# Layer 2 of the experts: both halves of the weights in one 512-column matmul, bias and gate split between ScalarE and VectorE

## The diff under test

The low half and the high half of w2 become one tensor, w2s[:, 2, ...]. In layer 2 the high half of the hidden rows is multiplied with both in one matmul of 512 columns, which fills the whole bank: columns 0 to 255 hold the sum with the high weights, 256 to 511 the sum with the low weights. The low half of the hidden rows is multiplied with the high weights in a second, 256-column matmul into columns 0 to 255. The two halves of the bank are then added by VectorE: y holds gate times bias, written by ScalarE during layer 1, and VectorE adds gate times the right half, and then gate times the left half. TensorE waits for y_ready of the tile two before in place of y_taken. The load of the next b2 waits for ScalarE's reads in place of VectorE's.

```diff
-        w2s = [sb(f"w2s{i}", [P, MT * D], f32r) for i in range(2)]
+        w2s = sb("w2s", [P, 2, MT * D], f32r)
...
 # loads
-                tally.next(y_taken, ST)
+                tally.next(b2_gated, ST)
                 load_b2(e)
...
 # ScalarE
+            def gate_b2(n):
+
+                if n == 0:
+                    tally.next(list_kept)
+                    tally.next(b2_in, 16)
+                act.activation(y[:, n, :], b2c[:, :], ACT.Copy, scale=gate_now[:, n:n + 1])\
+                   .then_inc(b2_gated, 1)
...
                     if 3 <= k < 3 + PIECES:
                         split_w2(k - 3)
+                    if k >= 2 * MT - ST // 2:
+                        for n in (0, 1):
+                            gate_b2(2 * (k - (2 * MT - ST // 2)) + n)
...
 # TensorE
-                    tally.wait(y_taken, tally.add(y_taken) - 2)
+                    tally.wait(y_ready, tally.add(y_ready) - 2)
                     for m in range(MT):
-                        for i, (a, b) in enumerate(SPLITS):
-                            last = pe.matmul(YB[n % 2][:, 0:D], hid[a][:, m, n * P:(n + 1) * P],
-                                             w2s[b][:, m * D:(m + 1) * D],
-                                             start=(m == 0 and i == 0), stop=(m == MT - 1 and i == 2))
+                        at_end = m == MT - 1
+                        for wide in (False, True) if at_end else (True, False):
+                            if wide:
+                                last = pe.matmul(YB[n % 2][:, :].rearrange("p (a d) -> p a d", a=2),
+                                                 hid[0][:, m, n * P:(n + 1) * P],
+                                                 w2s[:, :, m * D:(m + 1) * D],
+                                                 start=(m == 0), stop=at_end)
+                            else:
+                                pe.matmul(YB[n % 2][:, 0:D], hid[1][:, m, n * P:(n + 1) * P],
+                                          w2s[:, 0, m * D:(m + 1) * D], start=False, stop=False)
                     last.then_inc(y_full, 1)
...
 # VectorE
-                step(dve.tensor_copy(gate_now[:, :], gate_next[:, :]))
-                settle()
+                dve.tensor_copy(gate_now[:, :], gate_next[:, :]).then_inc(list_kept, 1)
...
                     if n == 0:
-                        tally.next(b2_in, 16)
+                        tally.next(list_kept)
+                    tally.next(b2_gated)
                     tally.next(y_full)
-                    dve.tensor_tensor(y[:, n, :], YB[n % 2][:, 0:D], b2c[:, :], ALU.add)\
-                       .then_inc(y_taken, 1)
+                    step(dve.scalar_tensor_tensor(y[:, n, :], YB[n % 2][:, D:2 * D], gate_now[:, n:n + 1],
+                                                  y[:, n, :], ALU.mult, ALU.add))
                     if has_next and n < PIECES // 2:
...
-                    tally.next(y_taken)
-                    dve.tensor_scalar(y[:, n, :], y[:, n, :], gate_now[:, n:n + 1], None, ALU.mult)\
-                       .then_inc(y_ready, 1)
+                    settle()
+                    dve.scalar_tensor_tensor(y[:, n, :], YB[n % 2][:, 0:D], gate_now[:, n:n + 1],
+                                             y[:, n, :], ALU.mult, ALU.add).then_inc(y_ready, 1)
```

More of the change, by code:

```diff
@@ L45 @@
 FIRST_LOADS, LATE_LOADS = 6, 5
-EXPERT_STEPS = 19
+EXPERT_STEPS = 26
 PIECES = 8
@@ L418, in build_kernel @@
         y_full = sem("y_full")
-        y_taken = sem("y_taken")
+        list_kept = sem("list_kept")
+        b2_gated = sem("b2_gated")
         y_ready = sem("y_ready")
@@ L442, in build_kernel @@
             xhi_ready: 4, xlo_ready: 4, hidden_full: 2 * MT, gelu_done: 2 * MT,
-            hid_ready: 2 * MT, y_full: ST, y_taken: ST, y_ready: ST, scattered: 16 * ST,
+            hid_ready: 2 * MT, y_full: ST, list_kept: 1, b2_gated: ST, y_ready: ST, scattered: 16 * ST,
             carried: 1 + ST, dve_step: EXPERT_STEPS,
@@ L882, in split_w2 @@
                 n = MT * D // PIECES
-                act.activation(w2s[0][:, i * n:(i + 1) * n], w2raw[:, i * n:(i + 1) * n],
+                act.activation(w2s[:, 0, i * n:(i + 1) * n], w2raw[:, i * n:(i + 1) * n],
                                ACT.Copy).then_inc(w2hi_ready, 1)
+            def gate_b2(n):
[4 more added lines that the diff above has]
+                   .then_inc(b2_gated, 1)
             def split_x(g, turned=None):
@@ L1456, in low_w, with w1_halves, w2_halves @@
                 cols = slice(i * n, (i + 1) * n)
-                dve.tensor_tensor(halves[1][:, cols], raw[:, cols], halves[0][:, cols].bitcast(f32),
-                                  ALU.subtract).then_inc(lo_ready, 1)
+                hi, lo = halves(cols)
+                dve.tensor_tensor(lo, raw[:, cols], hi.bitcast(f32), ALU.subtract)\
+                   .then_inc(lo_ready, 1)
+            def w1_halves(cols):
+                return w1s[0][:, cols], w1s[1][:, cols]
+            def w2_halves(cols):
+                return w2s[:, 0, cols], w2s[:, 1, cols]
             over_t = [P, NE, NT]
@@ L1772, in expert @@
                     if 4 <= k < 4 + PIECES:
-                        low_w(k - 4, w2raw, w2s, w2hi_ready, w2lo_ready)
+                        low_w(k - 4, w2raw, w2_halves, w2hi_ready, w2lo_ready)
                     settle()
@@ L1785, in expert @@
                     if n == 0:
-                        tally.next(b2_in, 16)
+                        tally.next(list_kept)
+                    tally.next(b2_gated)
                     tally.next(y_full)
-                    dve.tensor_tensor(y[:, n, :], YB[n % 2][:, 0:D], b2c[:, :], ALU.add)\
-                       .then_inc(y_taken, 1)
+                    step(dve.scalar_tensor_tensor(y[:, n, :], YB[n % 2][:, D:2 * D], gate_now[:, n:n + 1],
+                                                  y[:, n, :], ALU.mult, ALU.add))
                     if has_next and n < PIECES // 2:
                         for i in (2 * n, 2 * n + 1):
-                            low_w(i, w1raw, w1s, w1hi_ready, w1lo_ready)
-                    tally.next(y_taken)
-                    dve.tensor_scalar(y[:, n, :], y[:, n, :], gate_now[:, n:n + 1], None, ALU.mult)\
-                       .then_inc(y_ready, 1)
+                            low_w(i, w1raw, w1_halves, w1hi_ready, w1lo_ready)
+                    settle()
+                    dve.scalar_tensor_tensor(y[:, n, :], YB[n % 2][:, 0:D], gate_now[:, n:n + 1],
+                                             y[:, n, :], ALU.mult, ALU.add).then_inc(y_ready, 1)
                     if has_next and 3 <= n < 7:
```

## The computation

```python
x = x + xattn(layernorm(x), ctx)            # 16 heads, 154 context rows
xt = layernorm(x).reshape(4096, 256)
scores = softmax(xt @ Wr)                   # 8 experts
G, idx = top_k(scores.T, 1024)
X_in = xt[idx]                              # 8 x 1024 x 256
h = gelu(X_in @ W1 + b1)                    # 8 x 1024 x 1024
X_e = h @ W2 + b2                           # 8 x 1024 x 256
out = zeros.at[idx].add(G[..., None] * X_e)
x = x + out
```

## The kernel as it stood

| | before |
|---|---|
| time, median of 3 runs | 784.85 us (782.77 to 786.72) |
| profiled execution's own time | 783.07 us |
| its span in the profile | 780.7 us |
| PE busy | 702.0 us, 90% |
| PEld busy | 508.0 us, 65% |
| DVE busy | 591.2 us, 76% |
| ACT busy | 370.4 us, 47% |
| POOL busy | 403.9 us, 52% |

### Its profile

The page is one execution under the profiler, slowest core; times in us unless marked ns, Lnnn a source line. Parts: engine busy times, 40 slices in busy tenths (PEclk is TensorE's granted clock), DMA queues, the critical chain, the costliest instruction groups (busy, mean ns, idle before and its releaser), DMA issues.

```text
span 780.7 us, 13724 instructions
## 1 busy us (share of the span) xinstructions
PE 702.0 (90%) x4464; PEld 508.0 (65%) x4464; DVE 591.2 (76%) x1293; ACT 370.4 (47%) x715; POOL 403.9 (52%) x434
## 2 busy tenths in 40 slices
PE   4689999899989989720699999999999999999996
PEld 3344445444544524520379889798897988979896
DVE  4856888877787775768896886968869688696661
ACT  3257586667757678244052351533515235152430
POOL 1045575758566676220618537285372854728215
PEclk9579999999999999655599999999999999999999
DMA  8553455357253660400305424354242543425203
GB/s 222 131 135 102 100 139 150 111 146 204 78 130 97 168 206 10 136 7 0 109 1 128 95 89 61 74 128 94 94 59 68 131 91 99 57 68 134 34 10 45
DMA packets 58696, 76.93 MB, mean 99 GB/s; under 512 B 7168, under 2 KB 46080, under 8 KB 58624
## 3 DMA queue, kind: packets, MB, share of 16 engines
q1 hardware_dynamic: 46368, 59.64, 27.7%
q0 software_dynamic: 12288, 16.79, 12.6%
HBM read 38.12 MB, written 16.78 MB: 70 GB/s over the span
## 4 chain that ended last, share of the span: by engine, by line
PE 77%; DVE 13%; POOL 4%; issue 3%; ACT 1%; DMA 1%; SPq 0%; DVEq 0%; POOLq 0%; ACTq 0%
PE bank L1275 23%; PE bank L1291 23%; PE bank L984 5%; PE bank L1003 5%; PE bank L1021 3%; PE bank L1017 3%; PE bank L968 3%; PE bank L1026 3%; DVE copies L1625 2%; DVE maxes L1398 2%; PE bank L1254 2%; PE bank L1041 2%; PE bank L955 1%; DVE kst L1364 1%; POOL sq L1853 1%
## 5 line engine op out<-in xcount | busy, mean ns | idle before, releaser
L1291 PE MATMUL bank<-w2s,hid 128*128 128x256 f32 x1536 | 192.2, 285 | 0.0
L1275 PE MATMUL bank<-xt,w1s 128*128 128x512 f32 x768 | 188.6, 401 | 1.5 <-DVE xt L1763 1.5
L1291 PEld LDWEIGHTS bank<-w2s,hid 128*128 128x128 f32 x1536 | 187.0, 192 | 0.7
L1853 POOL TENSOR_TENSOR sq<-ex 128x512 f32<-128x512 f32 x128 | 140.3, 1112 | 89.0 <-ACT ex L720 88.5
L1275 PEld LDWEIGHTS bank<-xt,w1s 128*128 128x128 f32 x768 | 143.0, 190 | 32.8 <-issue 1.9
L900 ACT ACTIVATE hact<-bank,b1c 128x512 f32<-128x512 f32 x128 | 88.2, 689 | 103.5 <-PE bank L1275 103.5
L1398 DVE TENSOR_REDUCE maxes<-bank 128x3 f32<-128x462 f32 (+1 forms) x192 | 102.1, 581 | 24.5 <-PE bank L984 23.9
L1938 POOL TENSOR_TENSOR carrier<-carrier 128x1 f32<-128x1 f32 x72 | 32.3, 448 | 157.9 <-DVE tok_next L1740 105.0
L1958 POOL DMA_INDIRECT out_dram<-y,tok_now x64 | 105.6, 1650 | 14.4 <-issue 9.8
L1775 DVE TENSOR_TENSOR hid<-hact,hid 128x512 fp32r<-128x512 f32 x128 | 109.3, 854 | 2.2
L890 ACT ACTIVATE xt<-bank 128x512 fp32r<-128x512 f32 x32 | 19.0, 598 | 143.6 <-PE bank L1254 143.6
(11 more groups left out here) (189 smaller groups left out, 889.7 us busy)
## 6 DMA issues: line engine op xcount, KB each, us to landing
qs<-qhi SPq DMA_DIRECT2D x64, 128.0 KB, 2.5
w1raw<-w_dram SPq DMA_DIRECT2D x8, 1024.0 KB, 8.0
w2raw<-w_dram SPq DMA_DIRECT2D x8, 1024.0 KB, 5.6
ks<-kst SPq DMA_DIRECT2D x96, 48.0 KB, 1.9
xc<-x_dram SPq DMA_DIRECT2D x8, 512.0 KB, 3.8
qs<-qlo SPq DMA_DIRECT2D x32, 128.0 KB, 2.5
xr<-x_dram SPq DMA_DIRECT2D x8, 512.0 KB, 5.5
out_dram<-x SPq DMA_DIRECT2D x8, 512.0 KB, 5.6
```

The lines of the kernel that those rows point to most:

```text
L1275: last = pe.matmul(HIDB[k % 4][:, :], w1s[a][:, at:at + P], xt[b][:, d, h * CT:(h + 1) * CT], start=(i == 0 and d == 0), stop=(i == 2 and ...
L1291: last = pe.matmul(YB[n % 2][:, 0:D], hid[a][:, m, n * P:(n + 1) * P], w2s[b][:, m * D:(m + 1) * D], start=(m == 0 and i == 0), stop=(m == ...
L1853: pool.tensor_tensor(sq[:, (quad % 2) * 4 + 2 * i + part, :], e, e, ALU.mult)\
```

## Measured

Run time stayed within half a per cent, down by 0.34%.

| | before | after |
|---|---|---|
| time, median of 20 runs each | 783.72 us (782.17 to 786.91) | 780.45 us (778.03 to 783.32) |
| ratio to before | | 0.9966, 95% interval 0.9953 to 0.9979 |
| profiled execution's own time | 783.07 us | 782.53 us |
| its span | 780.7 us | 780.7 us |
| first VectorE read of a layer 2 bank to the last | 357.0 us | 353.4 us |

A forecast was written before the change was run, and what follows sets the result against it. The prediction took TensorE's own pace to bound the expert part. From 784.85 us it took 5 us for the merged matmuls and added 0.1 us for the last tile's second add: 780.0 us, range 775.0 to 784.0.

The forecast's parts named there:

- the kind that was given 0.34: Whole kernel: a time within 0.5% of the kernel before, chance 0.34.
- What bounds the part: Expert part: TensorE's own pace sets the end; the change helps only by what it takes from that pace.
- What a merged matmul saves: Layer 2: three narrow matmuls, 360 ns, become one wide and one narrow, 353 ns; 3.6 us less, 5 us taken.
- The allowance: Finished matmul groups: if each carries some 60 ns fixed cost, 12 ns a triple are saved, 6.1 us in all.
- a cost of each instruction: Layer 2 on TensorE: streamed columns stay the same; only the cost per instruction falls.
- VectorE: harmless: Layer 2 tiles: two adds near 0.43 us, 0.1 us more; idle 0.42 us in transposition tiles falls to about 0.2.
- ScalarE: no delay: Layer 1's last four gelus: two copies behind each, 1.49 us in a 1.40 us beat; about 0.4 us behind, nobody waits.
- The tail: End of the kernel: the last tile's second add costs 0.1 us.
- The way to the slower side: Layer 2: VectorE's adds take 0.75 us each, TensorE waits, 8 us lost, 788 us; slower by over 0.5% given 0.08.

## Afterwards

### Why the forecast time was right and its gain too large

The forecast was 780.0 us, and the kernel took 780.45. Part of this is luck: the kernel before was at 784.85 us by its first three runs and at 783.72 us by twenty, and this 1.1 us made up for a good part of the error in the gain. The forecast gain was 5 us, the measured one is 3.3 us between the medians and 2.7 us by the ratio, and the expert part in the two traces is 3.6 us shorter. A gain of over 0.5% was held the likeliest (0.58); the measured 0.34% is of the kind that was given 0.34.

**What bounds the part: right.** TensorE has no idle time in layer 2 before or after. With three narrow matmuls put back into the changed kernel, all else left changed, it took 783.67 us, ratio 0.9996 to the kernel before. With the wide matmul alone in the kernel before it took 779.58 us, ratio 0.9955 (0.9940 to 0.9970), which holds the whole change's 0.9966 (0.9953 to 0.9979). So the main cause of the gain is TensorE's pace in layer 2: eight pairs of a 512-column and a 256-column matmul take 2.82 us a tile, eight triples of 256-column matmuls 2.88 us. 64 tiles times 0.06 us is 3.8 us. Whether the rest of the change costs a little outside the experts stays open: in the three traces of kernels that have it the first tile is read at 418.1 to 421.1 us, in the three without it at 416.4 to 417.5 us. With one trace of each kernel that is not shown to be more than the spread, and the kernel with three narrow matmuls put back bounds it to about 1 us.

**What a merged matmul saves: the step that was mis-sized.** Layer 2 has 512 triples of narrow (256-column) matmuls, each of which became a wide (512-column) and a narrow one. The forecast had 7 ns a triple from the rows (3.6 us), then allowed for a fixed cost of some 60 ns in each finished group of matmuls, which would make 12 ns a triple (6.1 us), and took 5 us. The runs show no such fixed cost. In the changed kernel the last wide matmul of a tile and the first of the next take 0.47 us together until the next one starts, and inside a tile one takes 0.235 us. The tile times agree: 24 narrow are 2.88 us, 8 of each are 2.82 us, and in layer 1 6 wide are 1.40 us. If a wide one takes the same in both layers, that gives 232 ns wide, 120 ns narrow and about 0.01 us for a group. A triple went from 360 to 352.5 ns, by 7.5 ns, as the plain spacings already said; 512 triples are 3.8 us. The allowance rested on no row.

**What the saving is made of.** The forecast called it a cost of each instruction. The runs show more. With 64 in place of 128 weight columns in 22 of a tile's 24 matmuls (most of the sum for half of the rows is left out) the kernel before had tiles of 2.74 us, 6.4 ns less a matmul with the same columns streamed. If the other half of the columns costs as much, a 128-column load costs TensorE about 13 ns that no streaming hides (an estimate, twice 6.4), and that is nearly all of the 13.3 ns by which a narrow matmul exceeds its 256 columns at 2.4 GHz (106.7 ns). With the same halving in 12 of 16 matmuls the changed kernel went from 2.82 to 2.76 us a tile, 5 ns a matmul: about 7 ns after a wide one and 3 ns after a narrow one. That it is the load and not the bank's rows, which are halved with it, is argued and not shown. The change leaves out one load of hid[0] in three, which was loaded twice in a row, and by this estimate should win 13 ns a triple. It wins 7.5, since a wide matmul (232 ns) exceeds its 512 columns (213.3 ns) by 19 ns, 6 ns more than the narrow one exceeds its own. Layer 1's wide matmuls, which stream from one piece of memory and not from two, take 233 ns, and those of layer 2 up to 235 ns by their starts, so the two halves of w2s in one operand account for 2 ns at most. What the rest of these 6 ns is was not tested and stays open.

The Trainium skill, TensorE: Matmul & The Clock Gate, section "Back-to-back issue gap", gives N / 2.4 + 2.5 ns for the gap that it calls the isolated one, at the full clock. For 256 and 512 columns that would be 109.2 and 215.8 ns; the streams here, with a load for each matmul, have 120 and 232 ns, and the measurement decides. The same page, section "LDWEIGHTS (loading the stationary operand)", lets a load's time grow with its columns (P / 1.2, an estimate of 107 ns for 128). The trace agrees on the growth: the load's row took 192 ns for 128 columns and 134 ns for 64. What the pace feels of it is far smaller, 6.4 ns for 64 columns; loads of 192 ns in a stream of one matmul each 120 ns run for the most part under other matmuls.

**VectorE: harmless, as forecast, for a partly different reason.** Each of the two adds took 0.48 us, not the 0.43 us that was forecast. Yet its idle time in a tile with a transposition was 0.44 us after and 0.42 us before, where the forecast had it fall to 0.2. Before, it waited about 0.25 us for ScalarE's split of the turned rows between the multiply and its own split; the longer second add now fills that gap. The bank is freed later, when the second add ends, 1.0 us after the first began (675.22 to 676.22 us). TensorE comes back to it a whole tile of 2.82 us or more after it filled it, so about 1.8 us are left.

**ScalarE: no delay.** With two copies behind each of the last four gelus of layer 1 a lag of 0.4 us was forecast; the gelus stayed 1.40 us apart. Two copies take 0.90 us by their ends, but each instruction starts some 0.1 us ahead of the end of the one before, so the starts add up to 0.59 + 0.81 = 1.40 us, just the beat. The sum of the durations overstated this queue, whose instructions overlap.

**The tail: right.** From VectorE's read of the last tile to the end of the span it is 6.18 us before and 6.27 us after, the 0.1 us that was forecast.

**The way to the slower side did not occur.** It was that VectorE's two adds would take 0.75 us each and hold TensorE up. They took 0.48 us, and TensorE waited for VectorE's signal of a finished tile (y_ready) nowhere from the first tile on.

### What to carry to other kernels

Where TensorE is bound by its own stream, merging two matmuls that share their weights saved little: what one matmul costs above its streamed columns (most likely the exposed part of one weight load), less what the wider matmul costs more. Here it was 7.5 ns of 360 ns, 2% of layer 2 and 0.3% of the kernel, and it came through only because the second add that it costs was off the path. Take the price from the distance of starts in the trace, over a whole tile, and let no cost into the sum that no row shows. When another engine has two short waits in a beat, look at both before saying how much slack a longer operation leaves.

### What the runs showed of the hardware that was not expected

- The columns of a matmul's weights count behind a busy TensorE: halving them from 128 to 64, and with them the rows of the bank written, took 5 to 6.4 ns on average from each matmul's spacing, with 256 as with 512 columns streamed.
- A VectorE operation of 0.69 us took 4.06 us while GpSimd worked. In the kernel before, at the start of an expert:

```profile
635.30 4.06 DVE L1775 TENSOR_TENSOR hid<-hact,hid 128x512 fp32r<-128x512 f32 x1
...
635.76 1.62 POOL L1928 TENSOR_TENSOR values<-hot_hi,cb 128x512 bf16<-128x512 bf16 x1
636.77 2.03 POOL L1928 TENSOR_TENSOR values<-hot_hi,gate 128x768 bf16<-128x768 bf16 x1
```

 It ended at 639.36 us, 0.56 us after GpSimd's at 638.80. In the kernel after it is the cast ahead of it that falls into that time and takes 3.37 in place of 0.42 us:

```profile
589.54 3.37 DVE L1795 CAST hid<-hact 128x512 fp32r<-128x512 f32 x1 [0.16 <-ACT hact L909]
589.56 1.62 POOL L1953 TENSOR_TENSOR values<-hot_hi,cb 128x512 bf16<-128x512 bf16 x1
...
590.58 2.04 POOL L1953 TENSOR_TENSOR values<-hot_hi,gate 128x768 bf16<-128x768 bf16 x1
```

 That is why the mean of the one line fell (854 to 693 ns) and that of the other rose (434 to 568 ns) with nothing changed in either. TensorE ran on through both. That the two engines contend for memory is the likely reason; no run here tested it.
